# The beginning of a four-layer attention and expert kernel: halves of x and the context, a new order for the first keys, queries and scores, and weights made whole by GpSimd

## The edit

- x and the context are loaded in halves of four tiles. SP issues x's first half and then the context's first; ScalarE's queue x's second half, Wk, Wq, then the context's second half. Statistics, variances and `pool_rstd` of the first norm go in two parts, and the padding of each weight waits for its own load, Wk first.
- TensorE multiplies `ident` by itself nine times into bank 5 before it waits for the context, whose tiles it transposes half by half.
- In layer 0 TensorE's order becomes: keys 0 and 1 (now into banks 4 and 5), the bias transpose (bank 7), `turn(0)`, values of the first half, queries 0 and 1, `turn(1)`, values of the second half, `phase(0)`, the wait for `v_copied`, `phase(1)`, queries 2 and 3, keys 2 and 3, the mask, `phase(2)`. ScalarE's order follows it; its copies of layer 0's keys and queries have no bias any more (layer 0 has none).
- On GpSimd the masked keys of tile 0 come before the constants, those of tiles 1 to 3 after `identb`, the other constants behind them.
- VectorE does only the scales of the weights (a maximum, a product, a reciprocal). The four wide operations go to GpSimd, behind the padding mask.

The core of the diff:

```diff
+            if L == 0:
+                act_first_keys(act, 0)
+                copy_xnT(0)
+                act_first_keys(act, 1)
+                act.wait_ge(S("ctx_ps"), 3)
+                act.activation(bcol[:, :, :].rearrange("p n c -> p (n c)"), bank[7][:, 0:16], ACT.Copy
+                               ).then_inc(S("ctx_copied"), 1)
+                copy_queries(range(0, 2))
+                copy_xnT(1)
+                copy_queries(range(2, 4))
+                act_first_keys(act, 2)
+                act_first_keys(act, 3)
...
+            if L == 0:
+                pe.wait_ge(S("w_pad"), 1)
+                pe.wait_ge(S("ctx_copied"), 1)
+                first_keys(0)
+                first_keys(1)
+                pe.wait_ge(S("ld_brow"), 64)
+                pe.wait_ge(S("brow_clear"), 2)
+                pe.transpose(bank[7][:, 0:2 * 8], brow[:, :, :].rearrange("p h r -> p (h r)"), ident[0:2 * 8, 0:2 * 8]
+                             ).then_inc(S("ctx_ps"), 1)
+            elif L == 2:
...
             turn(0)
+            if L == 0:
+                pe.wait_ge(S("ld_wv0"), 48)
+                first_values(0)
+                pe.wait_ge(S("w_pad"), 2)
             queries(0)
             queries(1)
             if L == 0:
-                pe.wait_ge(S("k_copied"), 4 * L + 3)
                 turn(1)
+                first_values(1)
             phase(0)
-            if L == 0:
-                queries(2)
             pe.wait_ge(S("v_copied"), L + 1)
             phase(1)
             if L > 0:
                 pe.wait_ge(S("k_copied"), 4 * L + 3)
                 turn(1)
             if L == 0:
+                queries(2)
                 queries(3)
-                pe.wait_ge(S("q_copied"), 4 * L + 4)
+                first_keys(2)
+                first_keys(3)
                 pe.wait_ge(S("consts"), 1)
                 for c in range(2):
                     mask_zeros(0, c)
             phase(2)
+            if L == 0:
+                pe.wait_ge(S("q_copied"), 4)
             turn_maxima(0)
+            if L == 0:
+                pe.wait_ge(S("k_copied"), 4)
...
+        def dve_weight_scales(dve, link):
+
+            dve.wait_ge(S("ld_wqr"), 48)
+            link(dve, dve.tensor_reduce(wsc[:, :].unsqueeze(2), wqr_groups, AX.X, ALU.max, apply_absolute_value=True))
+            link(dve, dve.tensor_scalar(wsc[:, :], wsc[:, :], 1.0 / WMAX, TINY, ALU.mult, ALU.max))
+            dve.reciprocal(wrc[:, :], wsc[:, :]).then_inc(S("w_scales"), 1)
+
+        def pool_quantised_weights(pool, link):
+
             wide = lambda t: t[:, :].unsqueeze(2).to_broadcast([P, 36, 32])
             flat = wqr[:, :, :].rearrange("p n k -> p (n k)")
-            dve.wait_ge(S("ld_wqr"), 48)
-            link(dve, dve.tensor_reduce(wsc[:, :].unsqueeze(2), v, AX.X, ALU.max, apply_absolute_value=True))
-            link(dve, dve.tensor_scalar(wsc[:, :], wsc[:, :], 1.0 / WMAX, TINY, ALU.mult, ALU.max))
-            link(dve, dve.reciprocal(wrc[:, :], wsc[:, :]))
-            link(dve, dve.tensor_tensor(v, v, wide(wrc), ALU.mult))
-            link(dve, dve.tensor_scalar(flat, flat, WMAX, -WMAX - 1.0, ALU.min, ALU.max))
-            link(dve, dve.tensor_scalar(flat, flat, MAGIC, MAGIC, ALU.add, ALU.subtract))
-            dve.tensor_tensor(v, v, wide(wsc), ALU.mult).then_inc(S("wq4"), 1)
+            pool.wait_ge(S("w_scales"), 1)
+            link(pool, pool.tensor_tensor(wqr_groups, wqr_groups, wide(wrc), ALU.mult))
+            link(pool, pool.tensor_scalar(flat, flat, WMAX, -WMAX - 1.0, ALU.min, ALU.max))
+            link(pool, pool.tensor_scalar(flat, flat, MAGIC, MAGIC, ALU.add, ALU.subtract))
+            pool.tensor_tensor(wqr_groups, wqr_groups, wide(wsc), ALU.mult).then_inc(S("wq4"), 1)
...
-            sp.dma_start(craw, a["ctx_1024"].rearrange("b p d -> p b d")).then_inc(S("ld_ctx"), 16)
+            sp.dma_start(x[:, 0:4, :], a["x"][0:4].rearrange("b p d -> p b d")).then_inc(S("ld_x0"), 16)
+            sp.dma_start(craw[:, 0:4, :], a["ctx_1024"][0:4].rearrange("b p d -> p b d")).then_inc(S("ld_ctx0"), 16)
...
-            pool.memset(wq[:, :, :, :], 0.0)
             pool.memset(half[:, :], -0.5)
             pool.iota(iotp[:, :], [[0, 1]], 0, 1).then_inc(S("rows_numbered"), 1)
-            link(pool, pool.memset(wk[:, :, :, :], 0.0))
-            pool.wait_ge(S("ld_w0"), 32)
-            pad(PAD[0:2])
-            pool.memset(tri[:, :], 1.0)
-            pool.memset(hmask[:, :], 1.0)
-            pool.memset(Va[:, :, :, DH:DH + 1], 1.0)
-            link(pool, pool.memset(Mp[:, :, :], 0.0))
-            pool_rstd(pool, link, XL[0], 0)
+            pool.memset(wk[:, :, :, :], 0.0)
+            link(pool, pool.memset(wq[:, :, :, :], 0.0))
+            pool.wait_ge(S("ld_w01"), 16)
+            pad(PAD[0:1])
+            pool.wait_ge(S("ld_w00"), 16)
+            pad(PAD[1:2])
+            link(pool, pool.memset(hmask[:, :], 1.0))
+            for i in range(2):
+                pool_rstd(pool, link, XL[0], i)
...
+            link(pool, pool.memset(Mp[:, :, :], 0.0))
+            pool_attention(pool, 0, range(1))
+            pool.memset(Va[:, :, :, DH:DH + 1], 1.0)
             pool.wait_ge(S("ident_ready"), 1)
             pool.tensor_copy(identb[:, :], ident[:, :]).then_inc(S("consts"), 1)
+            pool_attention(pool, 0, range(1, KB))
+            link(pool, pool.memset(tri[:, :], 1.0))
...
-            act.dma_start(x[:, :, :], a["x"].rearrange("b p d -> p b d")).then_inc(S("ld_x"), 16)
-            for n, k in enumerate(["L0_xattn_Wq", "L0_xattn_Wk"]):
-                act.dma_start(wraw[:, n, :], a[k]).then_inc(S("ld_w0"), 16)
+            act.dma_start(x[:, 4:8, :], a["x"][4:8].rearrange("b p d -> p b d")).then_inc(S("ld_x1"), 16)
+            for n, k in ((1, "L0_xattn_Wk"), (0, "L0_xattn_Wq")):
+                act.dma_start(wraw[:, n, :], a[k]).then_inc(S(f"ld_w0{n}"), 16)
+            act.dma_start(craw[:, 4:8, :], a["ctx_1024"][4:8].rearrange("b p d -> p b d")).then_inc(S("ld_ctx1"), 16)
...
+                    for i, tiles in enumerate(HALVES):
+                        dve.wait_ge(S(f"ld_x{i}"), 16)
+                        part_variance(dve, link, 0, i, tile_stats(dve, tiles, x))
+                    for i, tiles in enumerate(HALVES):
+                        normalise_tiles(dve, 0, i, x, xn, tiles)
+                    dve_weight_scales(dve, link)
...
-            pe.wait_ge(S("ld_ctx"), 16)
+            for _ in range(9):
+                pe.matmul(bank[5][:, 0:P], ident[:, :], ident[:, :], start=True, stop=True)
             for b in range(B):
+                if b % 4 == 0:
+                    pe.wait_ge(S(f"ld_ctx{b // 4}"), 16)
...
-PARTS = [[range(B)], ENDED, HALVES, ENDED, HALVES, ENDED, HALVES, ENDED]
+PARTS = [HALVES, ENDED, HALVES, ENDED, HALVES, ENDED, HALVES, ENDED]
```

## The computation

```python
x = x + _L0_xattn_ref(_layernorm(x), ctx_1024, ctx_1024, Wq, Wk, Wv, Wo)
x = x + _L0_ffn_ref(_layernorm(x), ...)       # 8 experts, each takes its top 128 tokens
x = x + _L1_xattn_ref(...)                    # with a mask of padding
x = x + _L1_ffn_ref(...)                      # weights and values rounded to whole numbers of a scale
x = x + _L2_xattn_ref(...); x = x + _L2_ffn_ref(...)   # 8 experts by argmax
x = x + _L3_xattn_ref(...); x = x + _L3_ffn_ref(...)   # 16 experts, four rounds

# layer 0's attention
q, k, v = split(queries @ Wq), split(keys @ Wk), split(values @ Wv)
scores = jnp.einsum('bhqd,bhkd->bhqk', q, k) / jnp.sqrt(dh)
scores = jnp.where(scores == 0, NEG_INF, scores)
out = softmax(scores) @ v;  return merge(out) @ Wo

# the weights of layer 1's feed-forward block, three of them
wb = w.reshape(O, I // 32, 32)
s = jnp.maximum(jnp.max(jnp.abs(wb), axis=-1, keepdims=True) / 7, 1e-12)
wq = jnp.clip(jnp.round(wb / s), -8, 7) * s
```

## The kernel as it stood

| what | us |
|---|---|
| median of the runs of the kernel before | 661.62 |
| lowest and highest | 657.7, 661.84 |
| the profiled execution | 656.91 |
| its span, from the first to the last instruction | 655.2 |
| VectorE's first maximum of layer 0 starts at | 25.64 |
| mean granted TensorE clock | 0.968 of full |

### Its profile

One profiled execution on the slowest core, in us unless ns is written; L12 is line 12 of the kernel. 1 busy time (PEld: TensorE's weight loads), 2 busy tenths in 40 slices (PEclk: granted clock), 3 DMA queues, 4 the chain that ended last, 5 costly groups with the idle time before them and its releaser, 6 DMA issues.

```text
span 655.2 us, 17635 instructions
## 1 busy us (share of the span) xinstructions
PE 573.2 (87%) x7031; PEld 374.3 (57%) x7057; DVE 439.4 (67%) x1205; ACT 300.8 (46%) x520; POOL 204.5 (31%) x323
## 2 busy tenths in 40 slices
PE   6789985699999978798999988898899899899893
PEld 3367751388566643366775554676366466476452
DVE  5878678784645367876656746665875876776771
ACT  2333440010443426425555572555486486476472
POOL 6626050220520030052125835201530530530563
PEclk9999987799999999899997999999999999999997
DMA  6690017001500000000001118002231231231220
GB/s 153 184 307 4 3 43 246 17 18 45 212 2 3 2 1 1 0 2 2 3 2 46 42 33 287 4 2 65 55 96 52 66 92 43 67 92 43 67 51 18
DMA packets 45298, 40.42 MB, mean 62 GB/s; under 512 B 13107, under 2 KB 36695, under 8 KB 45088
## 3 DMA queue, kind: packets, MB, share of 16 engines
q1 hardware_dynamic: 40304, 29.87, 14.6%
q0 software_dynamic: 3584, 8.76, 5.3%
q10 hardware_dynamic: 1328, 0.66, 0.4%
HBM read 30.71 MB, written 8.81 MB: 60 GB/s over the span
## 4 chain that ended last, share of the span: by engine, by line
PE 72%; DVE 14%; issue 5%; ACT 4%; DMA 3%; POOL 1%; DVEq 0%; POOLq 0%; ACTq 0%
PE psum L2020 8%; PE psum L1994 7%; PE psum L645 7%; PE psum L655 6%; PE psum L2004 5%; PE psum L706 5%; PE psum L622 4%; PE psum L570 4%; PE psum L716 2%; PE psum L924 2%; PE psum L1438 2%; DVE scr L1117 2%; PE psum L725 1%; DMA scr<-y_d,rowi 1%; PE psum L661 1%
## 5 line engine op out<-in xcount | busy, mean ns | idle before, releaser
L393 ACT ACTIVATE scr<-psum 128x1024 f32<-128x1024 f32 x64 | 65.5, 1024 | 98.0 <-PE psum L655 36.5
L1555 ACT ACTIVATE b1r<-big 128x512 f32 x160 | 87.9, 620 | 35.4 <-DVE be L1761 29.0
L494 DVE TENSOR_REDUCE Mp<-psum 128x8 f32<-128x1024 f32 x64 | 77.7, 1219 | 19.3 <-PE psum L667 10.0
L645 PE MATMUL psum<-scr 32*128 32x256 f32 x512 | 72.1, 400 | 9.4 <-ACT scr L393 4.0
L368 POOL TENSOR_TENSOR scr<-KT,hmask 128x256 f32<-128x256 f32 x64 | 39.6, 645 | 129.4 <-DVE scr L1357 42.3
L655 PE MATMUL psum<-Qa,scr 32*128 32x128 f32 x1024 | 74.2, 283 | 0.0
L570 PE MATMUL psum<-fill,identb 128*128 128x512 bf16 x223 | 61.9, 417 | 1.5 <-issue 0.6
L655 PEld LDWEIGHTS psum<-Qa,scr 32*128 32x128 f32 x1024 | 62.0, 186 | 1.9 <-issue 1.1
L645 PEld LDWEIGHTS psum<-scr 32*128 32x128 f32 x512 | 44.9, 184 | 28.8 <-issue 16.9
L1914 DVE COPY scr<-psum 128x512 f32<-128x512 f32 x48 | 33.2, 691 | 36.6 <-PE psum L2004 36.0
L2004 PEld LDWEIGHTS psum<-ident,scr 128*128 128x128 f32 x232 | 24.3, 140 | 46.5 <-issue 25.1
(11 more groups left out here) (408 smaller groups left out, 1205.9 us busy)
## 6 DMA issues: line engine op xcount, KB each, us to landing
y_d<-scr SPq DMA_DIRECT2D x36, 130.0 KB
big<-in_L_ffn_W SPq DMA_DIRECT2D x2, 2048.0 KB, 9.8
big<-in_L_ffn_W SPq DMA_DIRECT2D x8, 512.0 KB, 9.9
big<-in_L_ffn_W SPq DMA_DIRECT2D x1, 4096.0 KB, 13.7
b1r<-in_L_ffn_b SPq DMA_DIRECT2D x1, 2048.0 KB, 10.7
scr<-y_d,rowi POOLq DMA_INDIRECT x36, 3.4
scr<-in_ctx SPq DMA_DIRECT2D x1, 512.0 KB, 4.9
x<-in_x ACTq DMA_DIRECT2D x1, 512.0 KB, 5.7
```

Of the source, the lines that this page charges most:

```text
L393: act.activation(PT[i % 2][:, c, :], pair(WU), ACT.Exp, scale=SCALE).then_inc(S(f"exp{c}"), 1)
L494: dve.tensor_reduce(Mpe[:, :, :, :, c, DH], pair(2 * c).rearrange("p (r b j k) -> p r b j k", r=2, b=2, j=2), AX.X, ALU.max, negate=True). ...
L645: ins = pe.matmul(bank[2 * e + r][:, 2 * P * c:2 * P * c + 2 * P], QT[rows, c, i, :], Km[rows, i % KB, c, :, :].rearrange("p v k -> p (v k)"),
L1555: ins = act.activation(W2d[d % len(W2d)][:, F * u:F * u + F], W2[k.layer][:, bass.ds(e * F, F)], ACT.Copy)
```

## Measured

Faster: a run takes 0.89% less time than it did.

| what | before | after |
|---|---|---|
| median of the runs, us (9 runs each) | 657.91 | 652.57 |
| lowest and highest, us | 656.73, 662.08 | 651.94, 657.29 |
| ratio after to before, 95% interval | | 0.9911 (0.9888 to 0.9935) |
| the profiled execution, us | 656.91 | 651.94 |
| its span, us | 655.2 | 650.2 |

The change makes the kernel 0.9% faster, by the ratio 5.9 us with an interval from 4.3 to 7.4. The two profiled executions differ by 5.0 us. The median of before, with six more runs beside the three shown above, is 657.91; so the level that I added my gain to was 3.7 us too high, and the absolute forecast of 656.8 lies 4.2 us above the measured median although the gain itself was close. All ratios here leave out executions that were over 1.5% longer than the fastest of their kernel, at a lower granted clock.

What follows compares the result with a forecast made beforehand. The chain to VectorE's first maximum bounds the start; TensorE's new order, 12.6 us from 7.55, plus mask and hand-overs moves it from 25.64 to about 20.85. Gain 4.8: 661.6 - 4.8 = 656.8 us, range 652.0 to 660.5.

Steps and rivals of the forecast that it cites:

- The yardstick: VectorE's first maximum (L494), 25.64 us before: what it gains the program gains; forecast about 20.85, gain 4.8 us.
- TensorE's sum: TensorE's new order from 7.55 us at fast prices up to the mask: terms sum to 12.6, so 20.2 us.
- rival (d): VectorE's scales wait for late weight loads and delay the values' copies: 665 us at a 20 us landing; chance 0.05.
- x's way: x's load, statistics and normalising before TensorE needs them at 9.5 us: off the path, delay to 0.9 us covered.
- the fast price: TensorE at 2.4 instead of 1.2 GHz from the keys on: two key projections 1.73 us instead of 3.75.
- rival (a): Warming doesn't hold, TensorE's clock rises at 12.3 us as before: 2.4 us lost, time 659.2; chance 0.20.
- the rule that I brought for the rival: Trainium skill: transposes don't count as busy work for TensorE's clock gate, so keys behind eight transposes could start slow.
- Part of the gain, not added: VectorE loses 5.3 us of weight operations in front of the values' copy; counted within the gain.
- my bounds by shape: GpSimd's four weight operations priced by nearest rows: 10.5 to 16.4 us, 5.3 if as on VectorE; 11 taken.
- The cover of 18.09 us: GpSimd's wait for VectorE's variance at 84.02 hides the weight operations; past 18.09 each us delays second norm by one.
- (b): Gain given back later, slow clock from 110 to 125 us covering more TensorE work: time 660.5; chance 0.10.
- (c): More than forecast: 652.9 at the runs' lower level, 652.2 with early context and clock rise, gain 5.5; chance 0.10.

Runs made afterwards that it cites:

- before, both: The kernel before with two parts added, the nine products of ident and the four wide weight operations on GpSimd: ratio 0.9970 (0.9949 to 0.9991).

## Review

### Why the prediction held, step by step

**The yardstick.** The maximum came at 20.06 us where I had 20.85, the norm 5.2 us earlier, the end 5.0. That the gain at the maximum is the program's gain held within 0.6 us. I had forecast 4.8 us; 5.0 is the difference of the profiled executions and 5.9 that of the ratio, whose interval holds 4.8. It moved within 1%, to which I had given 0.69. That 5.0 is so near to 4.8 is in part luck: at the maximum I was 0.8 us too careful, and 0.6 us was lost behind it (0.4 by the second norm, 0.2 after it), where I had put nothing.

**TensorE's sum.** Most terms of the sum were right: keys 1.76 and 1.72 (1.73 forecast), queries 1.79 (1.73), the four projections 3.63 with their hand-over (3.46), turn(0) 0.58 (0.44). The values cost 0.89 each instead of 1.08: half of a group that had slow records in it was too much. The scores cost 1.92 instead of 2.12, the bias transpose 0.16 instead of 0.25, and the hand-overs, 0.3 in the sum and some 0.2 behind it, took next to nothing. These differences make up the 0.8 us by which I was late. The keys began at 7.35 instead of 7.55, but the chain gains nothing by it: it counts them from 7.52, behind the transposes of the second half. I also called the old chain in the earlier trace rows a line without holes. It had three, waits for ScalarE's copies of 0.84, 1.26 and 0.99 us; the sum for the new order had none of them, rightly, but the prediction nowhere names them as part of the gain.

**The loads.** x in by 4.4 (4.2 forecast), the context's first half at 5.88 (5.7), the second at 6.86 (6.5). The weights' load was awaited for 0.56 us at 11.01, where I had expected it at 10.8 and the scales at 11.2; rival (d) stayed far off.

**x's way.** The argument "not on the path" held, but only because of the halves: with whole loads it is the path and costs 1.0 us. My cover of 0.9 us was in fact 0.3 (xn ready at 9.1, turn(0) at 9.37). On the path was the load of the context's second half, in at 6.81 us, which the prediction had timed and not put into the sum.

**The clock.** The decision for the fast price held; the price of rival (a) didn't. I took the moment of before, 12.3 us, as the moment without a working warm-up. Without any warming it was about 9.3, and the loss 1.1 us instead of 2.4. And the rule that I brought for the rival, that transposes don't count, doesn't hold for the keys that were fast behind transposes alone.

**The weights.** "Part of the gain, not added" was right, and the experiments make it sharper: alone, the move gains nothing (1.0011), and taken back, it takes everything (1.0004; in the traces 4.4 us of the 5.6 by the wait alone). On GpSimd the four operations took 9.5 us where I took 11; my bounds by shape were poor all the same, since one rounding costs 4.11 us and the clip of the same size 1.15. The cover of 18.09 us was real and what lies beyond is paid one for one at the norm, as the added roundings show (12.56 us more, 4.1 later).

**Given back, (b).** From the norm to the end it took 571.2 us before and 571.4 after. In the other traces, whose edits lie ahead of it, this stretch took 571.4 to 574.7 us (without the kernel of the added roundings). I can't say what makes it longer; as a rival with a definite price it was not borne out, as spread between executions it is there.

**The level.** The largest error of the number is none of the mechanism: the median of three runs lay 3.7 us above that of nine, and 2.3 to 3.0 above those of the four later groups of 14 to 35 runs (658.6 to 659.3). The profiled execution's own sum, 652.1, met the profiled 651.94. The measured median of 652.57 lies within 0.6 us of the lower end of my range, where only (c), with a chance of 0.10, had put it; it got there by the level that (c) names, not by an early context.

### What to carry to other kernels

A wait that a busy engine just covers is a wall of its own: before a part of a change is judged by a run of it alone, look in the chain for the next work that would stand at the same moment, and take both away together. In a fixed order by hand, the work that isn't needed for the first tile belongs into the holes where the critical engines wait for each other, behind the operation that feeds the other engine and not in front of it. A hole on TensorE of some microseconds can be paid twice, as a wait and as slow matmuls behind it (here 4.4 and 4.0 us). And where the clock can fall in one execution and not in the next, one trace's end time doesn't price a part of a change: look for stretches in which the granted clock differs first.

### What the runs showed of the hardware that I had not expected

- Transposes alone raised TensorE's clock: after 18 transposes of ident and the eight of the context, from 1.73 to 7.88 us, two key projections took 1.86 us (3.75 at the slow pace).
- After 4.09 us without work TensorE went on at a mean granted clock of 0.55, over 8.5 us of dense matmuls; with products of no use in the hole it stayed at 1.00.
- The granted clock also fell to 0.50 at about 27 us behind waits of 0.89 and 0.56 us ("before, both"), where in the kernel before it stayed at 1.00 behind the same waits. That was one execution each.
- The granted clock in the table of stretches doesn't show the slow start: it reads 1.00 from 8.66 to 12 us in the earlier trace rows, where a record costs twice what it does later. The records' durations do.
- On GpSimd an addition and subtraction of a constant over 1152 f32 columns took 4.11 us, a minimum and maximum of the same shape 1.15, a product 2.13. On VectorE all four lay between 1.05 and 1.65.
